# A Mamba phase in a language-model tower: decays two units ahead in three buffers, and another order of work inside a slot

## Chip, core and metric

One core of a Trainium2 chip runs the whole program. The metric is the device time of one execution in microseconds (us).

## The reference

The model has two layers over 16 rows (sequences) of 1024 tokens with 128 channels. Only the second layer's mixer is touched, a Mamba block at three scales: the row itself, every second token, every fourth token.

```python
xi, z = jnp.split(x @ in_w.T, 2, axis=-1)
xc = jax.nn.silu(conv_b + sum((xpad[:, k:k + T, :] * conv_w[:, k] for k in range(D_CONV))))
dt, Bm, Cm = jnp.split(xc @ xp_w.T, [dtr, dtr + D_STATE], axis=-1)
dt = jax.nn.softplus(dt @ dt_w.T + dt_b)
def step(h, inp):
    dt_t, B_t, C_t, x_t = inp
    h = h * jnp.exp(dt_t[:, :, None] * A) + (dt_t * x_t)[:, :, None] * B_t[:, None, :]
    return (h, jnp.einsum('bds,bs->bd', h, C_t))
y = ys.transpose(1, 0, 2) + xc * D_skip
return y * jax.nn.silu(z) @ out_w.T
```

There are 256 inner channels and 16 states for each; scales of 1024, 512 and 256 tokens are interpolated back, joined, projected and normalised.

## The kernel before

`lm_tower` runs phases one after the other; `mamba_phase` (from L1404) is one of them. It works on one row after the other. A row has 28 **units** (`NU`), each with states of 1024 columns for two blocks of 128 channels. Units 0 to 7 and 8 to 15 are the two halves of the first scale (the second half starts from carried states), 16 to 23 the second scale, 24 to 27 the third. Rows 1 to 14 go two at a time through a hardware loop.

A unit passes through every engine:

- PE spreads one state's B over the partitions into PSUM (`spread`, L2132, tile `m_work`). There is one such buffer.
- DVE multiplies it with `dtx` (L1974) and scans over time (L1998; L1995 for units 8 to 15, in two pieces), once per channel block. The scan needs the **decays** in `m_da`, made by ACT (`decays`, L1863), and writes states to `m_hb`, one of two buffers by parity.
- PE transposes the states in four quarters (`turn`, L2104) into two alternating PSUM banks (`m_stage`); ACT weighs each quarter with C (`weigh`, L1845); PE turns it back and sums over states (`back`, L2119, tile `m_y`). When a segment's last unit is summed, DVE gates it (`gate_out`, L1932, into `m_yg`).

**Slot** u is the stretch of program in which PE and ACT work on the states of unit u-1, while DVE scans ahead. I write T0 to T3 for the four transposes, W0 to W3 for the weighings, B0 to B3 for the sums, S for the spreading of unit u+1. The projections of the row, of the next row and of the row before are spread over the slots as **uses** U0, U1, ... by a fixed table (`plan`): PE makes one in the next bank (`produce`), ACT takes it out as C0, C1, ... (`consume`). Slots 0, 20, 21, 22, 24, 25 and 27 have none, slots 2, 3, 5, 14, 15 and 16 have one input projection (`xi`, L2058), slot 13 a `dt` and an `xi`, slot 18 a `ct` and an `out`, slots 19 and 23 two `dt` pieces each of the next row. After the second piece of such a pair ACT takes exp and log (L1834, L1836), and POOL then finishes the softplus and the product `dtx` in 11 long instructions (`softplus`, L1681 to L1691); it handles the next row's two channel blocks one after the other.

Four waits matter. Slot n of the staging banks may be written once all up to n-2 are taken (`s_taken >= n-1`). The scan of unit u+1 overwrites the buffer of unit u-1, so it waits until slot u's T3 is made (`s_ready`). S waits for the second multiplication of the unit in `m_work` (`s_u`). The decays wait for `dtx` (`s_dtx`) of their scale, and for the scan that last read their buffer; the next row's first decays are issued by ACT in its slot 27. The first `dt` piece of a pair waits for POOL's previous `dtx`:

```python
elif kind == "dt" and (j % 2 == 0) and not (first and (s, j) == (0, 0)):
    act.wait_ge(s_dtx, dtx_no(b, s, j // 2 if s == 0 else 0) - 1)
```

Of the kernel before, what the change touches and what calls it, by code (L numbers as in the profile page):

```python
# [1403 lines left out]
def mamba_phase(nc, g, h_in, h_out, w):  # L1404

    with ExitStack() as ctx:
# [9 lines left out]
        LAST_SEG = [max(g for g in range(NSEG) if SEGS[g][0] == s) for s in range(SCALES)]  # L1416
        CARRIED = UNITS[0]
        NU = sum(UNITS)
        PIECES = [DT2 * t // HALF for t in LEN]
        conv_w = sb("conv_w", [P, SCALES, TAPS, DI])  # L1420
        z_w = sb("z_w", [P, SCALES, DI])
# [15 lines left out]
        sz = [sb(f"sz{s}", [P, DT2, LEN[s]]) for s in range(SCALES)]  # L1437
        dt_ = [sb(f"dt{s}", [P, DT2, LEN[s]]) for s in range(SCALES)]
        dtx = [sb(f"dtx{s}", [P, DT2, LEN[s]]) for s in range(SCALES)]
        yg = sb("yg", [P, 2, DT2 * HALF])  # L1440
        carry = sb("carry", [P, DT2, ST])
        bc_f = sb("bc_f", [P, SEQ])
        bc = [sb(f"bc{s}", [P, LEN[s]], BF16) for s in range(SCALES)]
# [2 lines left out]
        t_relu = sb("t_relu", [P, UW])  # L1446
        t_ln = sb("t_ln", [P, UW])
        t_one = sb("t_one", [P, UW])
        da = sb("da", [P, 2, DT2, UW])
        zero = sb("zero", [P, DT2, NS[-1]])  # L1450
        hb = sb("hb", [P, 2, DT2, UW])
        fus_w = hb[:, 1, 0, 0:SCALES * DM].rearrange("p (s d) -> p s d", s=SCALES)
# [135 lines left out]
        def blocks(g, v, i):  # L1588

            out = []  # L1590
            for h in range(2):
                at = (2 * i + h) * P
                out.append((h, at, v * NS[g] + at // SEGS[g][2], at % SEGS[g][2]))
            return out

        def unit_before(b, u):

# [168 lines left out]
        def _(act):  # L1766
# [82 lines left out]
            def decays(b, u, begins):  # L1849
                g, v = seg_of(u)  # L1850
                s, t0, wd = SEGS[g]
                n = b * NU + u
                r = u % 2
                act.wait_ge(s_dtx, b * 4 + (2, 3, 4)[s])
                if not begins:
                    act.wait_ge(s_scan, (n - 1) * DT2)
                if g > 1 and v < 2:
# [17 lines left out]
            def main(b, k, base, odd, at, prev, nxt):  # L1875
                n, bank = base, odd
                for u in range(NU):
                    full = prev or u > 0
                    pu = unit_before(0, u)[1]
                    for i in range(QUART if full else 0):  # L1880
                        if i == 2:
                            if u + 1 < NU:
                                decays(b, u + 1, not prev and u == 0)
                            elif nxt:
                                decays(b + 1, 0, False)
                        weigh(n, bank, pu, i)
                        n, bank = n + 1, 1 - bank
                    if not full:
                        decays(b, u + 1, not prev and u == 0)
                    for use in at[u]:  # L1890
                        consume(n, bank, use, row_of(use, b), not prev and use[:2] not in NEXT_ROW)
# [11 lines left out]
            for n, use in enumerate(START):  # L1903
                if use == ("xp", 0, 0):
                    silu(n, [xc[0]])
                consume(n, n % 2, use, 0, True)
            decays(0, 0, True)
            batches(main, act)
            for i in range(QUART):
                weigh(END + i, (END + i) % 2, NU - 1, i)  # L1910
# [5 lines left out]
        def _(dve):  # L1916
# [8 lines left out]
            def gate_out(b, g, reused):  # L1925

                s, t, wd = SEGS[g]
                dve.wait_ge(s_y, units_done(b, g))
                dve.wait_ge(s_silu, sz_no(b, s))
                if reused or g > 1:  # L1930
                    dve.wait_ge(s_o, b * NSEG + (g - 1))
                nc.vector.tensor_tensor(yg[:, g % 2, 0:DT2 * wd].rearrange("p (d t) -> p d t", d=DT2), yps[:, :, 0:wd],  # L1932
                                        sz[s][:, :, t:t + wd], ALU.mult).then_inc(s_post, 1)

            def fused(b):
# [25 lines left out]
            def main(b, k, base, odd, at, prev, nxt):  # L1961
                for u in range(NU):
# [7 lines left out]
                    for d in range(DT2):  # L1970
                        if prev or u or d:
                            dve.wait_ge(s_scan, i * DT2 + d)
                        shape = [P, NS[g], wd]
                        nc.vector.tensor_tensor(ups[:].rearrange("p (n t) -> p n t", n=NS[g]),  # L1974
                                                work[:].rearrange("p (n t) -> p n t", n=NS[g]),
                                                dtx[s][:, d, t:t + wd].unsqueeze(1).to_broadcast(shape),
                                                ALU.mult).then_inc(s_u, 1)
                        if d == 0:
                            if 1 <= u <= CARRIED:
                                keep_states(b, u - 1)  # L1980
                            if 2 <= u <= CARRIED + 1:
                                dve.wait_ge(s_carry, b * CARRIED + (u - 1))
                            if t:
                                dve.wait_ge(s_carry, b * CARRIED + (v + 1))
                            if u == 0 and prev:
                                dve.wait_ge(s_ready, base)
                            elif prev or u >= 2:
                                dve.wait_ge(s_ready, base + (slot_at(at, u - 1, prev) + QUART))
                            dve.wait_ge(s_da, i + 1)
                        dve.wait_ge(s_u, i * DT2 + (d + 1))  # L1990
                        if t:
                            for m in range(NS[g]):
                                q = v * NS[g] + m
                                cut = slice(m * wd, (m + 1) * wd)
                                ins = nc.vector.tensor_tensor_scan(hb[:, r, d, cut], da[:, r, d, cut], ups[:, cut],  # L1995
                                                                   carry[:, d, q:q + 1], ALU.mult, ALU.add)
                        else:
                            ins = nc.vector.tensor_tensor_scan(hb[:, r, d, :], da[:, r, d, :], ups[:], 0.0, ALU.mult, ALU.add)  # L1998
# [38 lines left out]
        def _(pe):  # L2037
# [5 lines left out]
            def produce(n, bank, use, b, k, alone):  # L2043
# [37 lines left out]
                elif kind == "out":  # L2081
                    pe.wait_ge(s_post, b * NSEG + (s + 1))
                    x, _, wd = SEGS[s]
                    for d in range(DT2):
                        ins = nc.tensor.matmul(dst[:, 0:wd], out_w[:, x, d, :], yg[:, s % 2, d * wd:(d + 1) * wd],
                                               start=(d == 0), stop=(d == DT2 - 1))
                elif kind == "fuse":
                    if j == 0:
# [35 lines left out]
            def spread(b, u):  # L2124
# [8 lines left out]
                                           start=True, stop=True)  # L2133
                ins.then_inc(s_b, 1)

            def main(b, k, base, odd, at, prev, nxt):
                n, bank = base, odd
                for u in range(NU):
                    full = prev or u > 0
                    pb, pu = unit_before(b, u)  # L2140
                    reused = prev or u > 1
                    if full:
                        pe.wait_ge(s_scan, (b * NU + u) * DT2)
                        turn(n, bank, pu, 0)
                        turn(n + 1, 1 - bank, pu, 1)
                    if u + 1 < NU:
                        pe.wait_ge(s_u, (b * NU + (u + 1)) * DT2)
                        spread(b, u + 1)
                    elif nxt:
                        pe.wait_ge(s_u, (b * NU + (u + 1)) * DT2)  # L2150
                        spread(b + 1, 0)
                    lag = []
                    if full:
                        turn(n + 2, bank, pu, 2)
                        back(n, pb, pu, 0, reused)
                        turn(n + 3, 1 - bank, pu, 3)
                        back(n + 1, pb, pu, 1, reused)
                        lag = [(n + 2, pb, pu, 2, reused), (n + 3, pb, pu, 3, reused)]
                        n = n + QUART
                    for x, use in enumerate(at[u]):  # L2160
                        produce(n, bank, use, row_of(use, b), (1 - k) if use[:2] in NEXT_ROW or use[:2] in PREV_ROW else k,
                                False)
                        n, bank = n + 1, 1 - bank
                        if lag:
                            back(*lag.pop(0))
                    for one in lag:
                        back(*one)

# [408 lines left out]
```

## Time and profile before

| | |
|---|---|
| median of 3 runs | 11511.12 us (11504.69 to 11531.71) |
| the profiled execution, its own time | 11522.43 us |
| its span | 11520.7 us |
| PE / DVE / ACT / POOL busy in the span | 77% / 51% / 47% / 30% |
| a row of the Mamba phase (row 6) | 300.38 us |

The first and the last row differ a little in their uses. "Idle before" in a group of instructions is the time its engine stood still just ahead of them, with what ended it.

### The profile page before, as it was taken

Reading aid. Unit: us, or ns where it says so; the run is one execution under the profiler, and the core shown is the slowest. Engines: PE = TensorE matmul, PEld = TensorE weight load, DVE = VectorE, ACT = ScalarE, POOL = GpSimd, SP = SyncE. Lnnn points to the kernel's source line nnn. Section 1 sums busy time; section 2 is a strip of 40 time slices with the busy share of each in tenths; the row PEclk is TensorE's granted clock in tenths of the full one; section 3 lists DMA queues with packets and bytes.
Section 4 is the critical chain, followed back from the end, with each engine's and each line's share of the span. In section 5 each row is a group of like instructions: output and inputs, shape, how many; then the busy total and the mean of one; then the engine's idle time right before and its main releaser. Section 6 shows DMA issues by size and latency. Waiting matters only on the chain. (4 is left out here: it accounts for less than half of the span.)

```text
span 11520.7 us, 139139 instructions
## 1 busy us (share of the span) xinstructions
PE 8918.4 (77%) x45074; PEld 5500.9 (48%) x45281; DVE 5920.0 (51%) x8912; ACT 5434.3 (47%) x9698; POOL 3400.4 (30%) x2514
## 2 busy tenths in 40 slices
PE   5578888888899931677777777777777759999999
PEld 4412222222376620455555555555555546666666
DVE  2266666656322122677677777777777752222222
ACT  1124444444411210666666666666666653333333
POOL 7611100111133045344444444444444430000000
PEclk6579999989866975888888888888888889999999
DMA  2221122222000222000000000000000000000000
GB/s 87 58 36 28 26 34 32 34 34 34 10 18 14 70 66 62 1 4 4 5 4 5 4 5 4 5 4 5 4 5 1 4 22 8 9 7 9 7 9 8
DMA packets 211249, 227.32 MB, mean 20 GB/s; under 512 B 29193, under 2 KB 163505, under 8 KB 210248
## 3 DMA queue, kind: packets, MB, share of 16 engines
q1 hardware_dynamic: 182008, 169.50, 7.0%
q0 software_dynamic: 28672, 50.72, 1.5%
q8 instruction: 299, 4.90, 0.2%
q14 instruction: 270, 2.21, 0.1%
HBM read 139.32 MB, written 88.87 MB: 20 GB/s over the span
## 5 line engine op out<-in xcount | busy, mean ns | idle before, releaser
L1845 ACT ACTIVATE m_weighed<-m_stage,m_ct 128x256 f32<-128x256 f32 x3584 | 1420.9, 480 | 652.3 <-PE m_stage L2104 650.7
L593 ACT ACTIVATE a_pt<-a_score 128x1024 f32<-128x1024 f32 x1024 | 1037.0, 1024 | 1324.6 <-PE a_score L770 1321.3
L1998 DVE TENSOR_TENSOR_SCAN m_hb<-m_da,m_u 128x1024 f32<-128x1024 f32 x640 | 1463.2, 2286 | 362.7 <-ACT m_da L1863 230.2
L656 DVE TENSOR_REDUCE a_tops<-a_work 128x1 f32<-128x512 f32 x2048 | 1278.1, 683 | 430.3 <-PE a_work L743 415.0
L2104 PE MATMUL m_stage<-g_ident,m_hb 128*128 128x128 f32 x7168 | 1180.3, 301 | 205.5 <-ACT m_weighed L1845 149.0
L1974 DVE TENSOR_TENSOR m_u<-m_work,m_dtx 128x1024 f32<-128x1024 f32 x896 | 1102.5, 1231 | 380.0 <-PE m_work L2132 246.5
L2119 PE MATMUL m_y<-g_ident,m_weighed 128*128 128x128 f32 x7168 | 1161.1, 292 | 137.0 <-ACT m_weighed L1845 129.4
L1863 ACT ACTIVATE m_da<-m_dt,m_decay 128x511 f32<-128x511 f32 (+2 forms) x2048 | 1193.3, 673 | 28.2 <-POOL m_dtx L1691 28.2
L2119 PEld LDWEIGHTS m_y<-g_ident,m_weighed 128*128 128x128 f32 x7168 | 910.6, 151 | 487.0 <-ACT m_weighed L1845 231.9
L2104 PEld LDWEIGHTS m_stage<-g_ident,m_hb 128*128 128x128 f32 x7168 | 927.3, 155 | 434.8 <-ACT m_weighed L1845 295.4
L2374 DVE SCALAR_TENSOR_TENSOR t_h<-t_down,t_comb,t_h 128x128 f32<-128x128 f32 x1024 | 288.2, 344 | 1572.3 <-PE t_down L2430 1572.3
L2420 PE MATMUL t_up<-t_xt,t_up_w 128*128 128x512 f32 x2048 | 971.7, 619 | 69.5 <-ACT t_hid L2305 69.5
L2430 PEld LDWEIGHTS t_down<-t_down_w,t_hid 128*128 128x128 f32 x8192 | 954.8, 192 | 123.1 <-issue 115.7
L743 PE MATMUL a_work<-a_ks,a_qs 96*128 96x512 bf16 x2048 | 824.0, 409 | 230.5 <-DVE a_tops L656 90.9
L2430 PE MATMUL t_down<-t_down_w,t_hid 128*128 128x128 f32 x8192 | 955.8, 275 | 0.0
L2305 ACT ACTIVATE t_hid<-t_up,t_up_b 128x512 f32<-128x512 f32 x1024 | 657.4, 693 | 433.1 <-PE t_up L2420 427.6
L770 PE MATMUL a_score<-a_qs,a_ks 99*128 99x512 bf16 x2048 | 754.8, 397 | 92.2 <-issue 56.2
L743 PEld LDWEIGHTS a_work<-a_ks,a_qs 96*128 96x128 bf16 x2048 | 193.5, 98 | 1181.6 <-DVE a_tops L656 739.9
L1995 DVE TENSOR_TENSOR_SCAN m_hb<-m_da,m_carry,m_u 128x512 f32<-128x512 f32 x512 | 627.6, 1267 | 229.8 <-ACT m_da L1863 201.2
L2132 PE MATMUL m_work<-m_bc,m_pick 128*128 128x512 bf16 (+1 forms) x817 | 269.8, 412 | 548.7 <-DVE m_u L1974 539.9
L2058 PE MATMUL m_stage<-m_xts,m_conv_w 128*128 128x512 f32 (+1 forms) x1024 | 521.5, 667 | 209.2 <-ACT m_weighed L1845 192.9
L547 POOL TENSOR_TENSOR a_rope<-a_rope 128x1024 f32<-128x1024 f32 x32 | 75.2, 2349 | 2000.1 <-DVEq L674 2000.1
(291 smaller groups left out, 11969.2 us busy)
## 6 DMA issues: line engine op xcount, KB each, us to landing
part_rows<-a_parts SPq DMA_DIRECT2D x32, 768.0 KB, 4.4
a_qs<-part_rows SPq DMA_DIRECT2D x96, 256.0 KB, 8.7
a_ks<-part_rows SPq DMA_DIRECT2D x96, 256.0 KB, 8.3
slots_x<-e_zeros SPq DMA_DIRECT2D x20, 512.0 KB, 4.8
x_rows<-slots_x SPq DMA_DIRECT2D x16, 640.0 KB
slots_y<-x_outs SPq DMA_DIRECT2D x16, 640.0 KB, 4.5
first_layer_out<-g_h SPq DMA_DIRECT2D x16, 512.0 KB, 3.3
m_hl<-first_layer_out SPq DMA_DIRECT2D x16, 512.0 KB, 4.0
```

The source lines that it names most:

```text
L593: nc.scalar.activation(pt[:, s % RING, :], score[s % 2][:], ACT.Exp, scale=HD ** -0.5).then_inc(s_exp, 1)
L656: ins = nc.vector.tensor_reduce(tops[:, c, col:col + 1], work[:, cols], AX_X, ALU.max)
L743: ins = nc.tensor.matmul(work[:, cols], qs[k][0:KQ, use[1], use[2] * P:(use[2] + 1) * P], ks[k][0:KQ, use[1], cols], start=True, stop=True)
L770: ins = nc.tensor.matmul(score[s % 2][:, m * HALF:(m + 1) * HALF], ks[k][:, h, i * P:(i + 1) * P], qs[k][:, h, c * HALF:(c + 1) * HALF], s ...
L1845: ins = nc.scalar.activation(weighed[:, i, cut], stage[bank][:, cut], ACT.Copy, scale=ct[s][:, (t0 + t) // P, q:q + 1])
L1863: ins = nc.scalar.activation(da[:, r, d, m * wd + lead:(m + 1) * wd], dt_[s][:, d, t0 + lead:t0 + wd], ACT.Exp, scale=decay[:, s, d, q:q + 1])
L1974: nc.vector.tensor_tensor(ups[:].rearrange("p (n t) -> p n t", n=NS[g]), work[:].rearrange("p (n t) -> p n t", n=NS[g]), dtx[s][:, d, t:t ...
L1998: ins = nc.vector.tensor_tensor_scan(hb[:, r, d, :], da[:, r, d, :], ups[:], 0.0, ALU.mult, ALU.add)
L2104: ins = nc.tensor.transpose(stage[bank][:, to:to + P], hb[:, u % 2, d, at:at + P], g_ident)
L2119: ins = nc.tensor.matmul(yps[:, d, t:t + P], weighed[:, i, h * DI + d * P:h * DI + (d + 1) * P], g_ident, start=False, stop=(q == ST - 1 a ...
L2420: nc.tensor.matmul(ups[f][:], up_w[:, e, f * P:(f + 1) * P], xt[:, k, :], start=True, stop=True).then_inc(s_up, 1)
L2430: ins = nc.tensor.matmul(o, hid[:, e % 2, f, j * P:(j + 1) * P], down_w[:, e, f, :], start=(f == 0), stop=(f == FT - 1))
```

## The change

It does four things. `m_da` has three buffers, not two, and `m_yg` one, not two. ACT issues in slot u the decays of unit u+2, not u+1. They stand behind W2 now, ahead of it before. And the first use of a slot stands between T2 and T3 on PE, and so between W2 and W3 on ACT; the later uses follow. Buffers are handed out by a list (0, 1, 2 in turn, the last four units 0, 1, 2, 1).

```diff
+        DAS = 3
+        DA_AT = [u % DAS for u in range(NU - 4)] + [0, 1, 2, 1]
...
-        yg = sb("yg", [P, 2, DT2 * HALF])
+        yg = sb("yg", [P, DT2 * HALF])
...
-        da = sb("da", [P, 2, DT2, UW])
+        da = sb("da", [P, DAS, DT2, UW])
...
+        def order(uses, full):
+
+            if not full:
+                return [("use", x) for x in uses]
+            turns = [("turned", i) for i in range(QUART)]
+            uses = [("use", x) for x in uses]
+            return turns[:3] + uses[:1] + turns[3:] + uses[1:]
...
                 if not begins:
-                    act.wait_ge(s_scan, (n - 1) * DT2)
+                    back = next(x for x in range(1, NU) if DA_AT[u - x] == DA_AT[u])
+                    act.wait_ge(s_scan, (n - (back - 1)) * DT2)
...
+                    for kind, x in order(at[u], full):
+                        if kind == "turned":
+                            weigh(n, bank, pu, x)
+                            if x == 2:
+                                if u + 2 < NU:
+                                    decays(b, u + 2, not prev and u + 2 < DAS)
+                                elif nxt:
+                                    decays(b + 1, u + 2 - NU, False)
+                        else:
+                            consume(n, bank, x, row_of(x, b), not prev and x[:2] not in NEXT_ROW)
...
             decays(0, 0, True)
+            decays(0, 1, True)
...
-                if reused or g > 1:
-                    dve.wait_ge(s_o, b * NSEG + (g - 1))
+                if reused or g > 0:
+                    dve.wait_ge(s_o, b * NSEG + g)
...
-                                dve.wait_ge(s_ready, base + (slot_at(at, u - 1, prev) + QUART))
+                                dve.wait_ge(s_ready, base + (slot_at(at, u - 1, prev) + QUART + (1 if at[u - 1] else 0)))
...
+                    for kind, x in order(at[u], full):
+                        if kind == "turned":
+                            turn(n, bank, pu, x)
+                            lag.append((n, pb, pu, x, reused))
+                            if x == 1:
+                                feed(b, u, nxt)
+                            if x > 1:
+                                back(*lag.pop(0))
+                        else:
+                            produce(n, bank, x, row_of(x, b), (1 - k) if x[:2] in NEXT_ROW or x[:2] in PREV_ROW else k, False)
+                            if len(lag) > 1:
+                                back(*lag.pop(0))
```

The new function `feed` holds the wait and the spreading S, which stands behind T1 as before. In the slot with one use PE's order is below, T0 to B3 of slot 14 in the first row; `m_conv_w` rows are the use. Before:

```order
L2104 MATMUL m_stage0<-g_ident,m_hb 128x128 x4
L2104 MATMUL m_stage1<-g_ident,m_hb 128x128 x4
L2132 MATMUL m_work<-m_bc0,m_pick 128x512 x2
L2104 MATMUL m_stage0<-g_ident,m_hb 128x128 x4
L2119 MATMUL m_y<-g_ident,m_weighed 128x128 x4
L2104 MATMUL m_stage1<-g_ident,m_hb 128x128 x4
L2119 MATMUL m_y<-g_ident,m_weighed 128x128 x4
L2058 MATMUL m_stage0<-m_xts0,m_conv_w 128x512 x4
L2119 MATMUL m_y<-g_ident,m_weighed 128x128 x8
```

And in the changed kernel:

```order
L2116 MATMUL m_stage0<-g_ident,m_hb 128x128 x4
L2116 MATMUL m_stage1<-g_ident,m_hb 128x128 x4
L2144 MATMUL m_work<-m_bc0,m_pick 128x512 x2
L2116 MATMUL m_stage0<-g_ident,m_hb 128x128 x4
L2131 MATMUL m_y<-g_ident,m_weighed 128x128 x4
L2070 MATMUL m_stage1<-m_xts0,m_conv_w 128x512 x4
L2131 MATMUL m_y<-g_ident,m_weighed 128x128 x4
L2116 MATMUL m_stage0<-g_ident,m_hb 128x128 x4
L2131 MATMUL m_y<-g_ident,m_weighed 128x128 x8
```

The use moved ahead of T3, B1 stands between them, and the use has the other bank.

ACT in slot 23 (`m_weighed` is a weighing, `m_t_exp` and `m_t_relu` on `m_stage` are one `dt` piece taken out, the last two rows the exp and log that POOL waits for), before:

```order
L1845 ACTIVATE m_weighed<-m_stage1,m_ct1 128x256 x2
L1845 ACTIVATE m_weighed<-m_stage0,m_ct1 128x256 x2
L1858 ACTIVATE m_da<-m_zero 128x8
L1863 ACTIVATE m_da<-m_dt2,m_decay 128x255 x8
L1845 ACTIVATE m_weighed<-m_stage1,m_ct1 128x256 x2
L1845 ACTIVATE m_weighed<-m_stage0,m_ct1 128x256 x2
L1807 ACTIVATE m_t_exp<-m_stage1,m_cols 128x512
L1808 ACTIVATE m_t_relu<-m_stage1,m_cols 128x512
L1807 ACTIVATE m_t_exp<-m_stage0,m_cols 128x512
L1808 ACTIVATE m_t_relu<-m_stage0,m_cols 128x512
L1834 ACTIVATE m_t_exp<-m_t_exp 128x1024
L1836 ACTIVATE m_t_ln<-m_t_exp 128x1024
```

In the changed kernel:

```order
L1855 ACTIVATE m_weighed<-m_stage1,m_ct1 128x256 x2
L1855 ACTIVATE m_weighed<-m_stage0,m_ct1 128x256 x2
L1855 ACTIVATE m_weighed<-m_stage1,m_ct1 128x256 x2
L1869 ACTIVATE m_da<-m_zero 128x8
L1874 ACTIVATE m_da<-m_dt2,m_decay 128x255 x8
L1817 ACTIVATE m_t_exp<-m_stage0,m_cols 128x512
L1818 ACTIVATE m_t_relu<-m_stage0,m_cols 128x512
L1855 ACTIVATE m_weighed<-m_stage1,m_ct1 128x256 x2
L1817 ACTIVATE m_t_exp<-m_stage0,m_cols 128x512
L1818 ACTIVATE m_t_relu<-m_stage0,m_cols 128x512
L1844 ACTIVATE m_t_exp<-m_t_exp 128x1024
L1846 ACTIVATE m_t_ln<-m_t_exp 128x1024
```

The first piece stands ahead of W3, and both pieces now come from bank 0, where each had its own.

ACT in slot 26, up to the first weighing of slot 27 (`m_o1` is the use taken out, `m_dt2` are decays of the third scale, `m_dt0` decays of the next row), before:

```order
L1845 ACTIVATE m_weighed<-m_stage1,m_ct2 128x256 x2
L1845 ACTIVATE m_weighed<-m_stage0,m_ct2 128x256 x2
L1863 ACTIVATE m_da<-m_dt2,m_decay 128x255 x8
L1845 ACTIVATE m_weighed<-m_stage1,m_ct2 128x256 x2
L1845 ACTIVATE m_weighed<-m_stage0,m_ct2 128x256 x2
L1814 ACTIVATE m_o1<-m_stage1 128x1
L1815 ACTIVATE m_o1<-m_stage1 128x1
L1816 ACTIVATE m_o1<-m_stage1 128x512
L1845 ACTIVATE m_weighed<-m_stage0,m_ct2 128x256 x2
```

In the changed kernel:

```order
L1855 ACTIVATE m_weighed<-m_stage1,m_ct2 128x256 x2
L1855 ACTIVATE m_weighed<-m_stage0,m_ct2 128x256 x2
L1855 ACTIVATE m_weighed<-m_stage1,m_ct2 128x256 x2
L1874 ACTIVATE m_da<-m_dt0,m_decay 128x511 x4
L1824 ACTIVATE m_o1<-m_stage0 128x1
L1825 ACTIVATE m_o1<-m_stage0 128x1
L1826 ACTIVATE m_o1<-m_stage0 128x512
L1855 ACTIVATE m_weighed<-m_stage1,m_ct2 128x256 x2
L1855 ACTIVATE m_weighed<-m_stage0,m_ct2 128x256 x2
```

The decays of slot 26 are those of the next row's unit 0 now, and the use and W3 stand behind them.

## Rows read from the trace of the kernel before

**Rows 1.** The page and its groups by line, of the whole run

```profile
L1998 DVE TENSOR_TENSOR_SCAN m_hb<-m_da,m_u 128x1024 f32<-128x1024 f32 x640 | 1463.2, 2286 | 362.7 <-ACT m_da L1863 230.2
...
L1995 DVE TENSOR_TENSOR_SCAN m_hb<-m_da,m_carry,m_u 128x512 f32<-128x512 f32 x512 | 627.6, 1267 | 229.8 <-ACT m_da L1863 201.2
...
L1974 DVE TENSOR_TENSOR m_u<-m_work,m_dtx 128x1024 f32<-128x1024 f32 x896 | 1102.5, 1231 | 380.0 <-PE m_work L2132 246.5
...
L1932 DVE TENSOR_TENSOR m_yg<-m_y,m_sz 128x1024 f32<-128x1024 f32 x64 | 69.8, 1091 | 466.7 <-PE m_y L2119 466.7
...
L1807 ACT ACTIVATE m_t_exp<-m_stage,m_cols 128x512 f32<-128x512 f32 (+1 forms) x128 | 81.3, 635 | 109.7 <-POOL m_dtx L1691 62.4 <-PE m_stage L2079 47.3
```

**Rows 2.** Stretches of row 6: us, then busy time of each engine, PEclk

```profile
6425.05:6725.43 300.38, 215.19 (x1154) 152.86 (x1165) 218.83 (x175) 203.50 (x429) 143.32 (x91) 0.88 0.02 4
...
6456.28:6467.82 11.54, 9.49 (x44) 5.72 (x43) 8.10 (x6) 6.16 (x14) 4.92 (x4) 0.85 0.01 2
6476.95:6489.22 12.27, 9.53 (x52) 7.78 (x52) 10.11 (x14) 6.50 (x15) 3.42 (x9) 0.86 0.00 0
...
6522.65:6570.87 48.22, 33.98 (x170) 24.23 (x171) 43.00 (x45) 30.48 (x64) 29.27 (x14) 0.84 0.08 23
6570.87:6584.73 13.86, 10.59 (x46) 6.47 (x47) 10.56 (x9) 9.40 (x22) 5.23 (x7) 0.88 0.00 0
6584.73:6594.57 9.84, 7.86 (x43) 5.12 (x43) 6.17 (x6) 6.59 (x14) 8.55 (x8) 1.00 0.01 2
...
6631.78:6641.86 10.08, 7.99 (x56) 6.18 (x56) 7.83 (x5) 6.35 (x15) 6.33 (x4) 1.00 0.00 1
...
6641.86:6715.36 73.50, 50.84 (x296) 37.73 (x297) 55.18 (x33) 57.12 (x130) 52.66 (x22) 0.86 0.00 1
```

**Rows 3.** Timeline of PE in slot 14 of row 6

```profile
6584.73 1.16 PE L2104 MATMUL m_stage<-g_ident,m_hb 128*128 128x128 f32 x8
...
6587.19 0.60 PE L2104 MATMUL m_stage<-g_ident,m_hb 128*128 128x128 f32 x4
...
6590.16 3.70 PE L2058 MATMUL m_stage<-m_xts,m_conv_w 128*128 128x512 f32 x8 [1.93 <-ACT m_weighed L1845]
6593.70 1.03 PE L2119 MATMUL m_y<-g_ident,m_weighed 128*128 128x128 f32 x8
```

**Rows 4.** Timeline of ACT in slot 14 of row 6

```profile
6585.37 1.57 ACT L1845 ACTIVATE m_weighed<-m_stage,m_ct 128x256 f32<-128x256 f32 x4 [0.19 <-PE m_stage L2104]
6586.81 2.56 ACT L1863 ACTIVATE m_da<-m_dt,m_decay 128x512 f32<-128x512 f32 x4
6589.26 1.57 ACT L1845 ACTIVATE m_weighed<-m_stage,m_ct 128x256 f32<-128x256 f32 x4
6593.90 0.69 ACT L1792 ACTIVATE m_xc<-m_stage,m_cols 128x512 f32<-128x512 f32 x1 [3.06 <-PE m_stage L2058]
```

**Rows 5.** Timeline of DVE, unit 16 of row 6

```profile
6599.49 2.29 DVE L1998 TENSOR_TENSOR_SCAN m_hb<-m_da,m_u 128x1024 f32<-128x1024 f32 x1 [2.00 <-ACT m_da L1863]
6601.82 1.23 DVE L1974 TENSOR_TENSOR m_u<-m_work,m_dtx 128x1024 f32<-128x1024 f32 x1
6603.08 2.29 DVE L1998 TENSOR_TENSOR_SCAN m_hb<-m_da,m_u 128x1024 f32<-128x1024 f32 x1
```

**Rows 6.** Timeline of ACT, slots 23 and 24 of row 6

```profile
6682.09 0.69 ACT L1807 ACTIVATE m_t_exp<-m_stage,m_cols 128x512 f32<-128x512 f32 x1 [2.44 <-POOL m_dtx L1691]
...
6683.24 0.69 ACT L1807 ACTIVATE m_t_exp<-m_stage,m_cols 128x512 f32<-128x512 f32 x1
...
6685.63 1.06 ACT L1836 ACTIVATE m_t_ln<-m_t_exp 128x1024 f32<-128x1024 f32 x1
```

**Rows 7.** Timeline of POOL, slots 23 and 26 of row 6

```profile
6679.63 2.35 POOL L1691 TENSOR_TENSOR m_dtx<-m_dt,m_xc 128x1024 f32<-128x1024 f32 x1 [0.18 <-POOL m_dt L1690]
...
6712.70 2.36 POOL L1691 TENSOR_TENSOR m_dtx<-m_dt,m_xc 128x1024 f32<-128x1024 f32 x1 [0.18 <-POOL m_dt L1690]
```

**Rows 8.** Timeline of DVE in slot 11 of row 6

```profile
6552.24 6.97 DVE L1921 TENSOR_SCALAR m_xn<-m_hl,g_mean,g_rstd 128x128 f32<-128x128 f32 x8
```

More of the change, by code:

```diff
@@ L1852, in decays @@
                 n = b * NU + u
-                r = u % 2
+                r = DA_AT[u]
                 act.wait_ge(s_dtx, b * 4 + (2, 3, 4)[s])
                 if not begins:
-                    act.wait_ge(s_scan, (n - 1) * DT2)
-                if g > 1 and v < 2:
+                    back = next(x for x in range(1, NU) if DA_AT[u - x] == DA_AT[u])
+                    act.wait_ge(s_scan, (n - (back - 1)) * DT2)
+                if g > 1 and v < DAS:
                     nc.scalar.activation(da[:, r, :, ::wd], zero[:, :, 0:NS[g]], ACT.Copy)
@@ L1879, in main @@
                     pu = unit_before(0, u)[1]
[L1880 to L1887, printed above, removed]
-                    if not full:
-                        decays(b, u + 1, not prev and u == 0)
-                    for use in at[u]:
-                        consume(n, bank, use, row_of(use, b), not prev and use[:2] not in NEXT_ROW)
+                    if not full:
+                        decays(b, u + 2, True)
+                    for kind, x in order(at[u], full):
[8 more added lines that the diff above has]
+                            consume(n, bank, x, row_of(x, b), not prev and x[:2] not in NEXT_ROW)
                         n, bank = n + 1, 1 - bank
@@ L1929, in gate_out @@
                 dve.wait_ge(s_silu, sz_no(b, s))
-                if reused or g > 1:
-                    dve.wait_ge(s_o, b * NSEG + (g - 1))
-                nc.vector.tensor_tensor(yg[:, g % 2, 0:DT2 * wd].rearrange("p (d t) -> p d t", d=DT2), yps[:, :, 0:wd],
+                if reused or g > 0:
+                    dve.wait_ge(s_o, b * NSEG + g)
+                nc.vector.tensor_tensor(yg[:, 0:DT2 * wd].rearrange("p (d t) -> p d t", d=DT2), yps[:, :, 0:wd],
                                         sz[s][:, :, t:t + wd], ALU.mult).then_inc(s_post, 1)
@@ L1994, in main @@
                                 cut = slice(m * wd, (m + 1) * wd)
-                                ins = nc.vector.tensor_tensor_scan(hb[:, r, d, cut], da[:, r, d, cut], ups[:, cut],
+                                ins = nc.vector.tensor_tensor_scan(hb[:, r, d, cut], da[:, DA_AT[u], d, cut], ups[:, cut],
                                                                    carry[:, d, q:q + 1], ALU.mult, ALU.add)
                         else:
-                            ins = nc.vector.tensor_tensor_scan(hb[:, r, d, :], da[:, r, d, :], ups[:], 0.0, ALU.mult, ALU.add)
+                            ins = nc.vector.tensor_tensor_scan(hb[:, r, d, :], da[:, DA_AT[u], d, :], ups[:], 0.0, ALU.mult, ALU.add)
                         ins.then_inc(s_scan, 1)
@@ L2084, in produce @@
                     for d in range(DT2):
-                        ins = nc.tensor.matmul(dst[:, 0:wd], out_w[:, x, d, :], yg[:, s % 2, d * wd:(d + 1) * wd],
+                        ins = nc.tensor.matmul(dst[:, 0:wd], out_w[:, x, d, :], yg[:, d * wd:(d + 1) * wd],
                                                start=(d == 0), stop=(d == DT2 - 1))
@@ L2134, in spread, with feed @@
                 ins.then_inc(s_b, 1)
+            def feed(b, u, nxt):
+                if u + 1 < NU or nxt:
+                    pe.wait_ge(s_u, (b * NU + (u + 1)) * DT2)
+                    spread(*((b, u + 1) if u + 1 < NU else (b + 1, 0)))
             def main(b, k, base, odd, at, prev, nxt):
@@ L2143, in main @@
                         pe.wait_ge(s_scan, (b * NU + u) * DT2)
[L2144 to L2151, printed above, removed]
-                    lag = []
[L2153 to L2162, printed above, removed]
+                    lag = []
+                    for kind, x in order(at[u], full):
[10 more added lines that the diff above has]
+                                back(*lag.pop(0))
                         n, bank = n + 1, 1 - bank
-                        if lag:
-                            back(*lag.pop(0))
+                    if not full:
+                        feed(b, u, nxt)
                     for one in lag:
```

## Prediction

> **What bounds the kernel now.** I read the page first. In the 16 rows of the Mamba phase no engine is full: of row 6's 300.4 us PE is busy 215, DVE 219, ACT 204 and POOL 143 [rows 2]. So it is a chain through several engines, and the groups by line say where it waits. The scans wait 363 and 230 us, 431 of them for ACT's decays; the multiplications wait 380 us, 247 for PE's spreading; the gating waits 467 us for PE's sums; ACT waits 62 us for POOL's `dtx` [rows 1]. Idle time of DVE is only worth something where PE or ACT are waiting for it in turn, so I next read the timelines slot by slot. Row 6 stands for all.
>
> Slot 14 is a slot with one input projection [rows 3, 4]. Counted from its start, T3 stands at 2.46 us and W0 at 0.64; W2 is held back by four decays (2.45 from their start to W2's) and starts at 4.53; the use starts 0.90 after that, at 5.43, runs 3.54 to the next group, and B2 and B3 take 0.87: 9.84 [rows 2]. PE thus waits 1.93 us in it for ACT, and DVE's scan of this kind 2.00 us for the decays [rows 3, 5]. This is what the change gets at.
>
> From these rows come the pieces I reckon with: a group T or B is 0.44; T to its weighing 0.64; weighing to PE 0.90; the tail from the start of W3 to the next slot 0.90 + 0.44 = 1.34; decays 2.45; from the start of a 512-wide pass to ACT taking it 0.64 (6593.90, less the last pass's start at 6593.26) [rows 3, 4]. From a unit's scan to the end of its second multiplication it is 2.33 + 1.23 = 3.56 [rows 5]. All are at the full clock.
>
> **The change, part by part.**
>
> *Three buffers, decays two units ahead.* The scan no longer waits for decays. It then waits for T3, as its buffer of states must be empty. In slots without uses this is soon met; PE and ACT need 4.53 + 0.72 (W2) + 1.34 = 6.6 us for such a slot, from the pieces above, in the old order as in the new, and DVE itself 2 x (1.23 + 2.29) = 7.0 to 7.1 a unit [rows 5], so those slots stay as they are. The second `m_yg` goes: the product before was taken many slots ago, which hides the new wait; uncovered it would cost one slot's wait for `out`, four times a row. The longer `da` and the decays' count cost nothing.
>
> *The first use ahead of T3.* In slot 14 the use can start where T3 stood, at 2.46, 2.97 earlier. Behind it B1 (0.44), T3 to W3 (0.64) and the tail (1.34) now follow, 2.42 where 0.87 stood. The slot comes to 2.46 + 3.54 + 2.42 = 8.42, a gain of 1.4. But DVE's next scan waits for this T3, at 6.44. I take 0.9 from T3's start to the scan (0.60 for the group [rows 3], 0.3 for the wait). The second multiplication then ends at 6.44 + 0.9 + 3.56 = 10.9, which is 2.5 into slot 15, and S waits for it, where it stood at 1.1. The use of slot 15 starts at 2.5 + 0.5 + 0.44 + 0.44 = 3.9, and the slot comes to 3.9 + 3.54 + 2.42 = 9.9, as before. So a projection slot gains only behind a slot without this delay: slots 14 and 5, not 3, 15 and 16. For slot 5, whose use has to wait for W2, I get 1.5 (start 3.1 earlier, tail 1.6 longer). Slot 18 has a `ct` and an `out`: the second use waits for the first to be taken, and that stands behind the decays (W2 at 2.4, 0.7 for it, 2.45 for decays, 0.3 to take the `ct`), so it starts near 6.0 and the slot comes to 6.0 + 4 passes of 0.44 + 0.44 = 8.2, where it is 10.08 [rows 2]: 1.9. Slots 0, 8 and 17 give about 0.3 each. Gains: 1.4 + 1.5 + 1.9 + 0.9 = 5.7 us a row.
>
> *What the same order costs.* In slot 13 the `dt` piece of the third scale stands ahead of W3, with its exp and log, half as wide as those of 1.06 us each [rows 6], so near 1.3 for both. The projection behind waits for all before it: exp, log and W3 (0.8) are new ahead of it, less 0.7 by which the piece is taken earlier: 1.4. In slots 9 and 10 T3 comes 1.5 and 2.6 later, the scans with it, the second in part (it waited for decays before); they are followed by DVE's 7.0 us of normalising [rows 8], which leaves S of slot 12 a microsecond later: 1.0 of the 48.2 in slots 9 to 12 [rows 2]. In slot 1 T3, W3 and the tail stand exposed behind the use: 0.7. Four projections `z` in slot 6 share fewer free banks: 0.4. Losses: 3.5.
>
> *POOL's chain, slots 19 to 26.* This is the largest term. POOL needs 28.4 us from ACT's log (end 6686.69) to its last product (end 6715.06) [rows 6, 7], and it does this twice in a row for the next row's first scale. ACT's first `dt` piece in slot 23 stands ready and waits 2.44 us for the first product; it starts at 6682.09, right behind its end at 6681.98 [rows 6, 7]. So from slot 19's log on the row goes by POOL's clock, and what is gained in slots 20 to 22 is lost in this wait. Two things follow. First, in slot 23 the second piece is in the first's bank now. Before, PE had made it during the wait, and ACT took it at 6683.24; now PE starts when the first is taken, 6683.35, and ACT has it 0.1 + 0.44 + 0.64 later, near 6684.55. The log, and so POOL's second product, come 1.3 later, at 6716.4. Second, the next row's first decays need that product. They were in slot 27, which starts at 6715.36, after it; now they are in slot 26, on an engine that works in order. Queued behind them are the `out` taken, W3, and on PE B3 and all of slot 27. Slot 26 ends at 6716.4 + 0.1 + 2.45 + 0.7 (taking a use [rows 4]) + 1.34 = 6721.0, where it ended at 6715.36. Loss: 5.6 us of 73.5 [rows 2]. Extra time of ACT in slots 24 and 25 (the decays there wait for a scan, 0.6) is covered by this wait.
>
> **Sum.** 5.7 - 3.5 - 5.6 = 3.4 us a row slower. It counts in the 15 rows that have a next one: 51 us. The profiled execution took 11522.4, 11 above the median, so it would take 11573, and the median of runs 11562.
>
> **Bounds.** POOL's term is sure to 1 us. What is less sure is PE's clock. Slot 3, the same work as slot 14, takes 11.54 at a mean granted clock of 0.85 where slot 14 takes 9.84 at 1.00 [rows 2]: one stretch at the lower level (1.2 GHz for 2.4) costs 1.7. Slot 3, slot 5 (0.86), slots 9 to 12 (0.84) and slot 13 (0.88) have at least one each [rows 2]. Four fewer give 6.8 us a row, two more cost 3.4. The other small terms may be off by 2 us a row together.
>
> **The rivals.**
>
> *Faster, by the clock.* PE waits 1.93 us for ACT ahead of the projection in slot 14 [rows 3], and slots 3 and 5, built alike, ran below the full clock [rows 2]. The new order fills this gap. If the four lower stretches vanish, a row gains 6.8 and the sum is 3.4 faster, -51 us: 11460. It turns the sign from 3.4 us a row on, two such stretches, and is faster by 0.3% with all four. Against it: PE gets a new wait of 5 us in slot 26, and the waits in slots 9, 17 and 25 stay. The Trainium skill (TensorE: Matmul & The Clock Gate, section on HAM oscillation) has the gate fall back in idle gaps between bursts of matmuls. By that rule this rival gains weight.
>
> *Near the same.* Either half of these stretches vanishes, or the wait in slot 26 is there but smaller terms are 2 us kinder: about 1.0 to 2 us a row, 11525 to 11541.
>
> *The waits for decays come back in full.* 431 us of DVE's idle time [rows 1] would make it 11080. T3 stands right behind: the scan would wait for it, and for S.
>
> *Slower still.* The wait in slot 26 lets the clock fall once more, and so do the later T3: 3.4 more a row, 11613.
>
> **How the numbers follow.** A difference under 0.3% (35 us) can hardly be told from none. The forecast and "slower still" make 0.52 (0.42 and 0.10); what stays within 35 us I give 0.28; faster 0.20, of which 0.17 for the clock and 0.03 for more. The range is 11455 to 11620: the clock's rival at one end, "slower still" at the other. The likeliest case alone is 11535 to 11590.
>
> **What would show it.** Scans that wait for decays: near nothing. ACT's wait for POOL's `dtx`: up from 62 us, by some 4 us a row, with most of it ahead of decays (L1863's successor) in slot 26. Slots 19 to 26 of row 6: 79 us. Slot 14: 8.4, slot 15: 9.9, slot 18: 8.2. S waiting more for the multiplication. A row: 304. I am wrong if slots 19 to 26 take no more than 75, or if the granted clock of a row rises from 0.88 to 0.93 or more.

## The result, and the profile after

The changed kernel takes 11479.7 us (median of 12 runs, 11475.99 to 11488.68) where the kernel before takes 11504.88 (12 runs, 11493.37 to 11534.63): a ratio of 0.9976, with a 95% interval of 0.9967 to 0.9985. In a later comparison it was 11474.4 against 11538.24, a ratio of 0.9945 (0.9932 to 0.9959). So it is faster, by 0.2 to 0.6%. I had forecast 11562. The profiled execution of the changed kernel has a span of 11477.0 us.

From the page and its groups by line, the rows that answer to [rows 1] (line numbers of the changed kernel; times as there):

```profile
L2010 DVE TENSOR_TENSOR_SCAN m_hb<-m_da,m_u 128x1024 f32<-128x1024 f32 x640 | 1463.3, 2286 | 435.2 <-PE m_stage L2116 415.7
...
L1986 DVE TENSOR_TENSOR m_u<-m_work,m_dtx 128x1024 f32<-128x1024 f32 x896 | 1102.8, 1231 | 287.3 <-PE m_work L2144 157.4
...
L1874 ACT ACTIVATE m_da<-m_dt,m_decay 128x511 f32<-128x511 f32 (+2 forms) x2048 | 1188.6, 661 | 88.0 <-POOL m_dtx L1701 88.0
...
L2007 DVE TENSOR_TENSOR_SCAN m_hb<-m_da,m_carry,m_u 128x512 f32<-128x512 f32 x512 | 627.6, 1267 | 295.0 <-PE m_stage L2116 267.7
...
L1817 ACT ACTIVATE m_t_exp<-m_stage,m_cols 128x512 f32<-128x512 f32 (+1 forms) x128 | 80.9, 632 | 65.8 <-PE m_stage L2091 36.0 <-POOL m_dtx L1701 29.1
```

The scans no longer wait for decays: their 431 us of that are gone. But they stand idle longer than before, 435 and 295 us for 363 and 230, now for T3 (L2116). And ACT's decays wait 88 us for POOL, where they waited 28, while its `dt` pieces wait 29, where they waited 62. That scans stop waiting for decays and that POOL's wait moves to the decays is as forecast (the two waits together grew by 26 us, not by the 60 or so of 4 us a row), and neither makes a kernel faster.

What does is seen in the stretches of row 6, the slots of [rows 2]. In order: the whole row, slots 3, 5, 9 to 12, 13, 14, 18, 19 to 26, and 26 alone. The columns are the stretch, its us, busy time of PE, PEld, DVE, ACT and POOL, the granted clock, and DMA.

```profile
6406.91:6707.42 300.51, 206.80 (x1154) 149.72 (x1165) 217.86 (x174) 206.41 (x431) 143.10 (x90) 0.89 0.02 4
6439.03:6448.56 9.53, 7.54 (x44) 5.12 (x44) 7.11 (x6) 6.37 (x13) 3.79 (x3) 1.00 0.00 1
6457.63:6466.77 9.14, 8.07 (x52) 6.61 (x52) 6.94 (x13) 6.89 (x15) 3.02 (x9) 1.00 0.00 0
6500.79:6548.81 48.02, 30.78 (x170) 21.40 (x170) 42.27 (x44) 30.72 (x65) 29.05 (x14) 0.86 0.08 23
6548.81:6563.82 15.01, 10.80 (x46) 6.48 (x47) 11.05 (x9) 9.41 (x22) 6.58 (x8) 0.89 0.00 0
6563.82:6572.18 8.36, 7.82 (x43) 5.08 (x43) 2.53 (x3) 6.92 (x15) 7.45 (x6) 1.00 0.01 3
6608.45:6616.61 8.16, 7.70 (x55) 6.20 (x55) 7.04 (x4) 6.39 (x15) 6.34 (x4) 1.00 0.00 0
6616.61:6696.46 79.85, 50.32 (x296) 39.61 (x297) 60.95 (x35) 58.18 (x131) 54.16 (x24) 0.86 0.00 1
6683.74:6696.46 12.72, 6.45 (x42) 4.94 (x41) 10.89 (x7) 6.40 (x15) 8.60 (x5) 0.94 0.00 1
```

Slots 3 and 5 ran at 0.85 and 0.86 before and took 11.54 and 12.27 us [rows 2]. They run at 1.00 now, in all of the 14 rows inside the loop, and take 9.5 and 9.1. Slot 14 has 8.36 and slot 18 has 8.16, for 9.84 and 10.08. Against this, slots 19 to 26 have grown from 73.50 to 79.85, and most of that is slot 26. Before, it was:

```profile
6706.52:6715.36 8.84, 6.08 (x42) 4.57 (x41) 8.67 (x6) 6.87 (x19) 8.01 (x4) 1.00 0.01 2
```

Row 6 as a whole comes out even, but it does not stand for all rows. In both kernels slot 27 of the even rows carries the jump back of the hardware loop (10.1 us before, 11.0 now, and 6.6 and 7.5 in odd rows). In the kernel before, row 6 made up for it, as its slots 13 and 14 were 1.7 us shorter each than those of rows 5 and 7, at a fuller clock. Rows 5 and 7 go from 300.5 to 296.8. So the phase is the better measure, from its first transpose to the last, first before, then after (one stretch each):

```profile
4625.13:9396.00 4770.87, 3448.62 (x18282) 2448.41 (x18489) 3440.54 (x2715) 3230.10 (x6817) 2155.08 (x1353) 0.87 0.01 4
```

```profile
4628.79:9354.30 4725.51, 3273.11 (x18283) 2384.33 (x18489) 3429.73 (x2715) 3273.60 (x6845) 2157.06 (x1354) 0.90 0.01 4
```

It is 45.4 us shorter, 3.0 a row in the mean of rows 1 to 14, and spans differ by 43.7. PE has the same instructions and is busy 176 us less; its granted clock is up from 0.87 to 0.90.

What the lower clock costs can be read inside the kernel before, as the same slot stands there at either level. Slot 14 of row 5 and slot 14 of row 6:

```profile
6286.09:6297.62 11.53, 9.55 (x43) 5.71 (x43) 7.37 (x6) 6.59 (x14) 9.27 (x8) 0.85 0.00 0
6584.73:6594.57 9.84, 7.86 (x43) 5.12 (x43) 6.17 (x6) 6.59 (x14) 8.55 (x8) 1.00 0.01 2
```

Of the 14 rows inside the loop, slot 14 takes 9.84 us in eight and 11.5 in six; slot 3 takes 9.83 in seven and 11.5 in seven; slot 2 takes 10.57 in seven and 12.3 in seven; slots 15 and 18 are 1.7 us longer in three. In each case the long ones are those below the full clock. In the changed kernel all of these slots run at 1.00 in all 14 rows.

The POOL term can be read from the changed kernel's timelines of POOL and ACT in slot 26 of row 6 (start, us, line, and in brackets the idle time before it):

```profile
6688.84 2.36 POOL L1701 TENSOR_TENSOR m_dtx<-m_dt,m_xc 128x1024 f32<-128x1024 f32 x1 [0.18 <-POOL m_dt L1700]
```

```profile
6686.49 0.84 ACT L1855 ACTIVATE m_weighed<-m_stage,m_ct 128x256 f32<-128x256 f32 x2 [0.54 <-PE m_stage L2116]
6691.33 2.55 ACT L1874 ACTIVATE m_da<-m_dt,m_decay 128x511 f32<-128x511 f32 x4 [4.00 <-POOL m_dtx L1701]
...
6694.66 0.84 ACT L1855 ACTIVATE m_weighed<-m_stage,m_ct 128x256 f32<-128x256 f32 x2 [0.18 <-ACT m_o L1826]
```

ACT stands idle for 4.00 us until POOL's product ends at 6691.2, and W3 comes only after the decays and the use, at 6694.66.

### The profile page after: what moved, and what is told of

Read it like the earlier page. It is cut to its first block and busy times, and to the rows that moved or that the text cites. A ratio compares the mean times of both kernels' runs of the same rounds, so it can differ in the third digit from the quotient of the medians.

```text
span 11477.0 us, 139149 instructions
## 1 busy us (share of the span) xinstructions
PE 8743.9 (76%) x45074; PEld 5438.6 (47%) x45281; DVE 5910.9 (52%) x8912; ACT 5480.4 (48%) x9730; POOL 3402.0 (30%) x2514
## 5 line engine op out<-in xcount | busy, mean ns | idle before, releaser
L1855 ACT ACTIVATE m_weighed<-m_stage,m_ct 128x256 f32<-128x256 f32 x3584 | 1459.6, 473 | 1033.5 <-PE m_stage L2116 1020.0
L2116 PE MATMUL m_stage<-g_ident,m_hb 128*128 128x128 f32 x7168 | 1148.9, 296 | 199.3 <-ACT m_weighed L1855 156.0
L2116 PEld LDWEIGHTS m_stage<-g_ident,m_hb 128*128 128x128 f32 x7168 | 924.3, 153 | 368.0 <-ACT m_weighed L1855 227.1
L2432 PEld LDWEIGHTS t_up<-t_xt,t_up_w 128*128 128x128 f32 x2048 | 382.8, 197 | 478.1 <-issue 337.2
```

What stands on the lines that cost most here:

```text
L1855: ins = nc.scalar.activation(weighed[:, i, cut], stage[bank][:, cut], ACT.Copy, scale=ct[s][:, (t0 + t) // P, q:q + 1])
L2116: ins = nc.tensor.transpose(stage[bank][:, to:to + P], hb[:, u % 2, d, at:at + P], g_ident)
L2432: nc.tensor.matmul(ups[f][:], up_w[:, e, f * P:(f + 1) * P], xt[:, k, :], start=True, stop=True).then_inc(s_up, 1)
```

## The experiments

The **clock theory**: the gain is TensorE's clock. In the old order PE stood idle ahead of its uses, and some of them then ran at the lower level. The **decays theory**: the gain is that scans don't wait for decays. A third question was whether the loss in slot 26 is real. Ratios are to the kernel before, measured together with each. Times of slots and rows are means over the 14 rows inside the loop, where no row is named. The single `m_yg` stays in all kernels that start from the changed one.

**Filling the gap, with nothing else changed.** Multiplications by a zero matrix are added to the sums in `m_y`; they add 0.

```diff
+        WARM = {2: 10, 3: 8, 5: 10, 14: 8, 15: 8, 16: 8}
...
+                    for _ in range(WARM.get(u, 0)):
+                        nc.tensor.matmul(yps[:, 0, 0:P], zero_w[:], g_ident, start=False, stop=False)
                     for x, use in enumerate(at[u]):
```

> The kernel before, with multiplications by a zero matrix (8 in slots 3, 14, 15 and 16, 10 in slots 2 and 5) put where PE waits for ACT ahead of an input projection; they add 0 to the sums and fill the gap. Clock theory (the change gained because PE no longer idles ahead of projections, so that they run at the full clock): slots 3, 5, 14 take 9.9, 10 to 11 and 9.9 us in every row, slot 5 no longer 12.3, and a row is 4 to 5 us shorter, in all 65 to 80 us: near 11430. Decays theory (the change gained because scans no longer wait for decays): no difference, 11505, or slower by what the added work costs.

Measured: 11499.1 against 11544.0, a ratio of 0.9961 (0.9948 to 0.9975). The kernel does more work in the same order and is 45 us faster. Slots 3, 5 and 14 take 9.84, 10.58 and 9.84 us in all rows, as the clock theory has it. But the whole is less than the 65 to 80 us that I expected, since slots 4, 11, 18 and 19 are now below the full clock in more rows and have grown by 1.0 to 1.5 each (slot 11 from 9.52 to 10.75). The lower stretches moved on. So I filled more:

> The kernel before with multiplications by a zero matrix where PE waits ahead of uses in 14 slots, not 6 (2 to 6, 10, 11, 13 to 16, 18, 19 and 23). Clock theory: with six slots filled the lower clock came back in slots 4, 11, 13, 18 and 19; with these filled too, the row loses all of what it paid for it, near 7 us, and the ratio to before falls to 0.991 to 0.993. Rival (the lower stretches only move on to some other slot with work): 0.996 as with six.

Measured: 11392.3 against 11538.2, 0.9872 (0.9857 to 0.9888). That is 146 us, beyond what I expected (0.991 to 0.993), and more than the change itself gives. Slot 3 of row 6 before, PE's timeline:

```profile
6459.18 0.60 PE L2119 MATMUL m_y<-g_ident,m_weighed 128*128 128x128 f32 x4
6461.71 5.40 PE L2058 MATMUL m_stage<-m_xts,m_conv_w 128*128 128x512 f32 x8 [1.93 <-ACT m_weighed L1845]
```

And the same place in this kernel:

```profile
6402.01 0.60 PE L2122 MATMUL m_y<-g_ident,m_weighed 128*128 128x128 f32 x4
6402.44 1.95 PE L2164 MATMUL m_y<-g_ident,m_zero_w 128*128 128x128 f32 x16
6404.54 3.70 PE L2061 MATMUL m_stage<-m_xts,m_conv_w 128*128 128x512 f32 x8
```

PE waited 1.93 us for ACT, and the projection took 5.40. With the wait filled by 1.95 us of useless work it takes 3.70. In both it starts 5.43 us into the slot, so nothing but its own passes became shorter. Slots 2, 3, 14, 15 and 18 take 10.56, 9.84, 9.84, 9.93 and 10.07 in this kernel: just what they take in the kernel before in the rows in which they have the full clock. In the groups by line the mean of these projections is 667 ns before, 574 in the changed kernel and 551 here:

```profile
L2058 PE MATMUL m_stage<-m_xts,m_conv_w 128*128 128x512 f32 (+1 forms) x1024 | 521.5, 667 | 209.2 <-ACT m_weighed L1845 192.9 <-ACT m_t_relu L1808 14.9 <-ACT m_xts L1789 1.4
```

```profile
L2070 PE MATMUL m_stage<-m_xts,m_conv_w 128*128 128x512 f32 (+1 forms) x1024 | 436.2, 574 | 76.6 <-ACT m_weighed L1855 75.2 <-ACT m_xts L1799 1.4
```

```profile
L2061 PE MATMUL m_stage<-m_xts,m_conv_w 128*128 128x512 f32 (+1 forms) x1024 | 415.3, 551 | 35.4 <-ACT m_t_relu L1810 16.2 <-ACT m_weighed L1847 13.4 <-ACT m_xts L1791 1.4
```

A row of this kernel takes 293.1 us, against 301.4 before. So the stretches that filling removes cost the kernel before about 8.3 us a row; some are left (the phase has 0.91), and what those cost is not in this. The Trainium skill (TensorE: Matmul & The Clock Gate, section on HAM oscillation) has the gate fall back in idle gaps between bursts of matmuls. These traces agree: filling the gaps, with nothing else changed, brings 8.3 us a row.

**The order of uses alone**, with two buffers and decays one unit ahead, issued before W2:

```diff
-        DAS = 3
-        DA_AT = [u % DAS for u in range(NU - 4)] + [0, 1, 2, 1]
+        DAS = 2
+        DA_AT = [u % DAS for u in range(NU)]
...
-                            weigh(n, bank, pu, x)
                             if x == 2:
-                                if u + 2 < NU:
-                                    decays(b, u + 2, not prev and u + 2 < DAS)
+                                if u + 1 < NU:
+                                    decays(b, u + 1, False)
                                 elif nxt:
-                                    decays(b + 1, u + 2 - NU, False)
+                                    decays(b + 1, 0, False)
+                            weigh(n, bank, pu, x)
```

> The change's order of uses alone (first use ahead of T3), with two buffers of decays, issued one unit ahead and ahead of W2 as before. Clock theory: keeps all that the change gained in slots 2, 3, 5, 14, 15 and 18, and has not the wait for POOL in slot 26 (5.6 us in 15 rows, 84 us): 11480 - 84, near 11400. Decays theory: without the decays ahead nothing is gained, 11505 or more.

Measured: 11371.9 against 11544.0, 0.9849 (0.9836 to 0.9862). Everything that the change gained, and more, is there without decays ahead, and the time is below the 11400 that the clock theory gave. Slots 14, 15 and 18 take 8.35, 9.69 and 8.51 us, slot 26 takes 8.27. This speaks against the decays theory: without their part of the change the kernel is faster than with it. But it also lacks the wait for POOL in slot 26; the late decays below separate the two.

**The decays ahead alone**, the uses behind T3 as before:

```diff
-            return turns[:3] + uses[:1] + turns[3:] + uses[1:]
+            return turns + uses
...
-                                dve.wait_ge(s_ready, base + (slot_at(at, u - 1, prev) + QUART + (1 if at[u - 1] else 0)))
+                                dve.wait_ge(s_ready, base + (slot_at(at, u - 1, prev) + QUART))
...
-                            if len(lag) > 1:
+                            if lag:
```

> The three buffers and decays two units ahead, behind W2, with the uses behind T3 as before. W2 now comes at 2.2 us of a slot and not at 4.5, so a projection can start near 3.1, and T3, at 2.5, holds no scan up: a slot with a projection would be 7.5 us by its pieces, where it is 9.8 before and 8.4 to 9.7 after. The wait for POOL in slot 26 is there. By this (the position behind W2 is what fills the gap) 6 slots gain 2.3 each and the lower clock goes, 15 to 18 us a row less 5.6: 11300 to 11350. If instead the order of uses is what gains, this kernel has only the loss of slot 26: near 11590.

Measured: 11350.8 against 11544.0, 0.9829 (0.9816 to 0.9842), at the slow end of what the first branch gave. Each half alone beats the two together, and both fill the same gap: here W2 stands ahead of the decays, and a projection starts when W2 is taken. Most of this gain is not the clock's: the mean granted clock of the whole run is 0.857 here, and 0.856 to 0.859 in the nine runs of the kernel before. Slots 3, 14, 15 and 16 take 7.64 us, 2.2 to 2.3 less than before at the full clock. Four slots of its row 6 (slots 3, 5, 14 and 26):

```profile
6398.88:6406.52 7.64, 7.53 (x44) 5.10 (x43) 5.97 (x5) 6.26 (x14) 3.00 (x2) 1.00 0.01 2
...
6414.67:6425.37 10.70, 7.84 (x51) 6.62 (x51) 9.42 (x14) 6.59 (x15) 3.42 (x9) 1.00 0.01 2
...
6520.26:6527.90 7.64, 7.59 (x44) 5.08 (x43) 5.62 (x5) 6.79 (x15) 6.72 (x6) 1.00 0.02 3
...
6632.92:6644.76 11.84, 6.46 (x42) 4.95 (x41) 11.06 (x7) 6.29 (x15) 7.15 (x4) 0.88 0.01 2
```

A slot with a projection is 7.64 us, at 7.53 of PE work. Slots 2 and 5, where the first projection of a scale waits for all weighings, stay long (13.0 and 11.5), and slot 26 has its loss. Not separated is how much of the gain needs three buffers: no run has the decays behind W2 with two of them, one unit ahead.

**The next row's decays late.** In the changed kernel they are moved to slot 27:

```diff
-                            if x == 2:
-                                if u + 2 < NU:
-                                    decays(b, u + 2, not prev and u + 2 < DAS)
-                                elif nxt:
-                                    decays(b + 1, u + 2 - NU, False)
+                            if x == 1 and u == NU - 1 and nxt:
+                                decays(b + 1, 0, False)
+                            if x == 3 and u == NU - 1 and nxt:
+                                decays(b + 1, 1, False)
+                            if x == 2 and u + 2 < NU:
+                                decays(b, u + 2, not prev and u + 2 < DAS)
```

> The changed kernel, but the next row's first decays are issued in slot 27 behind W1, and its second ones behind W3, so that nothing in slot 26 waits for POOL. If that wait costs 5.6 us a row on the path: slot 26 falls from 12.7 to 7.5 or 8, slots 27 and 0 together grow by up to 2, in all 3 to 4 us in 15 rows: near 11430. If the wait is covered by POOL's own chain or by DVE: 11480.

Measured: 11374.5 against 11544.0, 0.9854 (0.9839 to 0.9869). Slots 26, 27 and 0 take 7.24, 8.11 and 8.20 us for 12.72, 9.00 and 7.43, so 5.6 less, and the row 6.7 less. That is more than the 3 to 4 that I gave it. Slot 26 of row 6 now:

```profile
6639.67:6646.81 7.14, 6.04 (x43) 4.53 (x42) 6.37 (x5) 3.97 (x11) 6.76 (x3) 1.00 0.00 0
```

The loss in slot 26 was real, and on the path in full. And this kernel is the fair test of the decays theory: it has the change's order of uses and decays two units ahead, without the wait in slot 26, and it is no faster than the order alone (0.9854 against 0.9849; a row of 291.7 against 291.6 us). In the change's order, decays ahead are worth nothing.

The same move in the kernel with the decays ahead alone:

> Decays ahead in three buffers with the old order of uses, and the next row's first decays in slot 27. If slot 26's wait for POOL is the same loss as in the changed kernel, slot 26 falls from 11.9 to near 7.3, and 5 to 6 us a row go: 80 us below the kernel with the decays ahead alone, a ratio of 0.975 to 0.977 to before. If POOL or DVE set the pace otherwise, 0.983 stays.

Measured: 11244.0 against 11538.2, 0.9748 (0.9735 to 0.9762). Slot 26 takes 6.27. This is what I expected, at its fast end, and it shows something that I had not looked for: it differs from the kernel of the late decays above by the order of uses alone, and a row takes 283.1 us against 291.7 (0.9748 against 0.9854). Once decays are ahead and behind W2, the change's new order costs 8.6 us a row, though its clock is the higher one (0.91 against 0.88 over rows 1 to 14).

**A mixed order.** Against the kernel just above:

```diff
+        AHEAD = (2, 5, 9, 18)
+
-        def order(uses, full):
+        def order(uses, full, u):
...
-            return turns + uses
+            return turns[:3] + uses[:1] + turns[3:] + uses[1:] if u in AHEAD else turns + uses
```

> As the decays ahead with the late next row, but with the first use ahead of T3 in slots 2, 5, 9 and 18, where a first input projection waits for all weighings or T3 is not waited for. By the slots of the two orders (13.0 against 10.3 in slot 2, 11.5 against 9.1 in slot 5, 0.4 in each of the others) 5 to 6 us a row under the old order: a ratio near 0.968. If DVE takes the difference back in the slots behind: 0.975.

Measured: 11191.2 against 11538.2, 0.9699 (0.9686 to 0.9712). It is the fastest version, 3.0% under the kernel before and some 280 us under the changed one, between my two cases (0.968 and 0.975). Slots 2 and 5 take 9.69 and 9.13, 5.5 us less together, as expected. But a row gains only 2.4: slots 3 and 6 each grow by 1.2 (to 8.81 and 10.57), and slots 19 to 26 by 2.1. That DVE, held up by the later T3, is behind this is my reading; no run tests it.

**The changed kernel again**, in the same comparison as the mixed order:

> The changed kernel itself on the chip of this call, to be compared with before and with the other kernels here: 0.9965 to 0.9985 of before if the chip makes no difference. The kernel before varied more from run to run than this one; by the clock theory it should do so again, as its projections fall in and out of the lower clock.

Measured: the 0.9945 told above, so my band missed: the whole interval (0.9932 to 0.9959) lies below it. The kernel before has read 11505 to 11544 in its three comparisons, the changed one 11480 and 11474. The expected difference in scatter did not show here: 22 us (9 runs) and 18 us (5 runs). In the first comparison it had (41 us against 13, 12 runs each), so it stays unsettled.

## Why the prediction was wrong

*What bounds the kernel* was right: a chain through the engines, in which DVE's idle time ahead of scans is worth nothing by itself. That idle time rose from 593 to 730 us, in a faster kernel.

*The pieces* held where the clock was full, for the slots with uses. Slot 14 was forecast at 8.4 and took 8.36, slot 18 at 8.2 and took 8.16, slot 15 at 9.9 and took 9.69, with S coming 2.48 us into it where I had 2.5. From PE's timeline of the changed kernel, around the start of slot 15:

```profile
6572.18 1.04 PE L2116 MATMUL m_stage<-g_ident,m_hb 128*128 128x128 f32 x8
6574.66 0.60 PE L2144 MATMUL m_work<-m_bc,m_pick 128*128 128x512 bf16 x2 [1.44 <-DVE m_u L1986]
```

The slots without uses did not stay as they were, as I had it: slots 21 and 22 went from 6.65 us to 7.7 and 7.6. They lie within POOL's time, next.

*POOL's chain* was right in mechanism and size: 79.85 us for slots 19 to 26, where I had 73.5 + 5.6 = 79.1. The second product ends 1.4 us later, counted from the start of slot 19 (74.6 against 73.2), where I had 1.3. The way was a little different: slots 20 to 22 were longer than before, by 2.6 us together, slots 19 and 23 shorter, and 3.9 of the 5.9 us lie in slot 26.

*The step that failed* is the one on bounds, where I set "PE's clock" aside as uncertainty and so put it at nothing in the sum: all pieces were at the full clock, while the slots of before that I subtracted from had the lower clock in them. I named the price (1.7 us a stretch) and what four stretches would give (6.8 a row), and gave the case 0.17. The slots outside 19 to 26 were forecast 2.2 us a row shorter (gains of 5.7, losses of 3.5), and they became 9.0 shorter: 301.4 - 73.8 = 227.6 before, 298.4 - 79.7 = 218.6 after. The missing term is 6.8 a row. With it the sum is 3.4 faster a row; 3.0 was measured.

Where it lies can be told slot by slot. The change leaves slots 2, 3, 5, 10, 14, 15 and 18 at the full clock in all rows. Before, they were above their own length at the full clock by 0.8, 0.9, 1.7, 1.2, 0.7, 0.4 and 0.4 us (for slots 5 and 10 that length is taken from the kernel with 14 slots filled): 6.1 together. So it was the clock, but spread over more slots than the four stretches that I named in row 6; that the totals meet so closely is in part luck, as slots 7 and 27, for which I forecast no change, lost 0.6 and 0.9.

"Row 6 stands for all" is the second error, and it hid the first. In row 6 slots 2, 14, 15 and 18 had the full clock before, and I took their lengths there for all rows. In the mean slot 14 gained 2.2, not 1.4, and slot 18 gained 2.3, not 1.9. Slot 5, at the lower clock in every row, gained 3.1 where I had 1.5.

Evidence for it was in the rows. Slot 14's gap of 1.93 us ahead of a projection was one that the change fills by its own order, and slots of the same kind differed by exactly what the clock explains. I took a new wait in slot 26 as a counterweight. That wait cost little in clock: moving it away gave 6.7 us a row, of which 5.6 lie in slots 26, 27 and 0, where it stood.

My signs of being wrong were badly chosen: neither showed. Slots 19 to 26 took 79.85, not 75, and row 6 went from 0.88 to 0.89 only, far from 0.93. PE idles no less than before (1452 us of the phase, 1322 before). What changed is where the lower clock falls. In the changed kernel it is left in slots 1, 7, 9, 12, 13, 17, 23, 24 and 25 of every row, and for shorter in a few more; of the `xi` passes outside slot 13 none runs at it, where 204 of 784 did before. One slip of arithmetic goes with this: 51 us off 11511 is 0.4%, where I wrote that the clock's rival would be faster by 0.3%.

*The smaller losses*: slot 1 lost 1.1 for 0.7, slot 6 lost 0.6 for 0.4. Slots 9 to 12 went from 48.2 to 48.0 and slot 13 from 13.9 to 15.0 in row 6; in the mean they went from 48.4 to 47.9 and from 14.9 to 15.0. Slot 12 did grow, from 11.0 to 14.1; slots 9 to 11 shrank by more, at a fuller clock.

What stays open: why the kernel before read 11505 us in the first comparison and 11544 and 11538 in the two later ones, while the changed one hardly moved. The clock would fit: the profiled run of before at 11522 us had a mean granted clock of 0.860, and its 18 runs in the later comparisons had 0.856 to 0.859. But no profile shows the slots in which those lost it. No run tests the single `m_yg` either.

## What to carry to other kernels

When a change moves heavy matmuls from behind a wait to ahead of it, sum both kernels at the clock that each slot was granted, not at the full one: here a projection at the lower clock took 1.7 us more, and the same 1.9 us wait stood ahead of it whether it ran at the one level or the other. Look at the granted clock by slot, not over a row, and in several rows: the same slot had the full clock in eight rows and not in six. And before an in-order engine's work is issued earlier, ask what its inputs wait for in the earlier place: here the decays of the next row met POOL's 28 us chain and held up a weighing that needed nothing of it; moving it back was worth more (some 100 us, 0.9%) than the whole change. And test the halves of a change one by one: here each was faster alone.

## What the runs showed of the hardware

Useless matmuls can pay. Filling PE's waits in 14 slots with multiplications by zero, 451 us of busy time in all, made the whole kernel 146 us faster, with no other edit. Filling only six of them gave 45 us, as the lower clock then came in slots that had it seldom or never before: in slot 4 in 13 of 14 rows, where it had it in none.
